# Eight strip buffers in place of two, and three slabs loaded at once, in a graph stack kernel

### What is the reference?

```python
def _gcn(x, A, W, b):
    Ah = A + 2.0 * jnp.eye(n)
    dn = rsqrt(Ah.sum(axis=1))            # guarded for zero degree
    return (dn[:, None] * Ah * dn[None, :]) @ (x @ W) + b

def _augment(A):
    Aa = A + I
    return Aa @ Aa * (1.0 - I)

def _topk_pool(x, A, p):
    score = jnp.tanh(x @ p / jnp.linalg.norm(p))
    vals, perm = jax.lax.top_k(score, k)  # k = half of the nodes
    return x[perm] * vals[:, None], A[perm][:, perm], perm

for i in range(1, DEPTH + 1):             # 2048 -> 1024 -> 512 -> 256 nodes
    A2 = _augment(A)
    x, A, perm = _topk_pool(x, A2, pool_w[i - 1])
    x = _bn(relu(_gcn(x, A, conv_w[i], conv_b[i])), bn_g[i], bn_b[i])
...
```

### Which lines change?

All eight strips of the second level get a buffer of their own, and ScalarE's wait for the store of strip rt - 2 is gone. Slabs 0, 1 and 2 are all issued ahead of the first strip's store; before, slabs 1 and 2 were issued ahead of strips 3 and 5.

```diff
-        nst = {1: [view(big, 88 + 4 * (rt % 2), [1024]) for rt in range(8)],
+        nst = {1: [view(big, kb, [1024]) for kb in (88, 92, 96, 100, 104, 108, 56, 60)],
                2: [view(big, 88 + 2 * rt, [512]) for rt in range(4)]}
...
                     sp.wait_ge(sem("two_out"), 32)
-                    slab_in(0)
+                    for n in range(3):
+                        slab_in(n)
                 for rt in range(TL[l]):
-                    if l == 1 and rt in (3, 5):
-                        slab_in(1 if rt == 3 else 2)
                     for q in range(QL[l]):
                         bk.wait_read(sp, f"nat{l}_{rt}_{q}")
                     sp.dma_start(a_dram[l][rt * P:(rt + 1) * P, :], nst[l][rt])\
...
             def natural(l, rt, q):
 
-                if rt >= 2 and q == 0 and l == 1:
-                    act.wait_ge(*at(f"a_out_{rt % 2}", l, 16 * (rt // 2)))
                 copy_out(f"nat{l}_{rt}_{q}", 0, nst[l][rt][:, q * CW[l]:(q + 1) * CW[l]],
                          aux(f"nat{l}_{rt}_{q}")[:, 0:CW[l]])
```

### What did one profiled run look like?

How to read it: one execution, slowest core, us unless ns; L and a number is a source line. 1 busy time by engine, 2 the same in 40 slices (tenths; PEclk the granted TensorE clock), 3 DMA queues, 4 the chain that set the end, 5 groups by cost and what they waited for, 6 DMA issues and landing times.

```text
span 713.5 us, 9724 instructions
## 1 busy us (share of the span) xinstructions
PE 681.5 (96%) x3517; PEld 369.7 (52%) x3517; DVE 252.0 (35%) x666; ACT 211.5 (30%) x418; POOL 168.8 (24%) x156
## 2 busy tenths in 40 slices
PE   8999999999998989999999999988999889999998
PEld 4565564465544656544444446545545444444445
DVE  4767776042469534100000001124212334254601
ACT  3876542122117734101000002325204341022401
POOL 2999920000104417221001000003400361000000
PEclk9999999999999999999999998899999999999999
DMA  9565369779980772596455013494573599097702
GB/s 326 191 229 178 117 254 404 285 237 353 335 79 2 270 320 89 119 246 172 93 137 147 29 30 134 154 333 159 201 259 111 179 375 381 1 383 277 283 1 59
DMA packets 90389, 141.48 MB, mean 198 GB/s; under 512 B 44152, under 2 KB 69648, under 8 KB 86512
## 3 DMA queue, kind: packets, MB, share of 16 engines
q1 hardware_dynamic: 82416, 109.65, 47.6%
q0 software_dynamic: 7936, 31.34, 12.2%
HBM read 103.44 MB, written 48.01 MB: 212 GB/s over the span
## 4 chain that ended last, share of the span: by engine, by line
PE 81%; DVE 7%; ACT 6%; DMA 4%; issue 2%; POOL 1%; SPq 0%; DVEq 0%; ACTq 0%; POOLq 0%
PE ps L1919 23%; PE ps L1612 17%; PE ps L1569 7%; PE ps L1502 5%; PE ps L1804 5%; PE ps L2003 4%; PE ps L1565 3%; PE ps L1735 3%; PE ps L1509 3%; PE ps L1753 2%; ACT mid L943 1%; DMA a_rows<-big 1%; PE ps L1527 1%; PE ps L1836 1%; DMA x_nat<-in_x 1%
## 5 line engine op out<-in xcount | busy, mean ns | idle before, releaser
L1919 PE MATMUL ps<-big 128*128 (+1 forms) x768 | 168.4, 382 | 2.6 <-DVE big L1400 2.6
L1612 PE MATMUL ps<-big,mid 128*128 128x512 f16 (+1 forms) x576 | 126.6, 379 | 1.7 <-DVE mid L1105 0.6
L1919 PEld LDWEIGHTS ps<-big 128*128 (+1 forms) x768 | 75.4, 98 | 93.3 <-issue 5.0
L1612 PEld LDWEIGHTS ps<-big,mid 128*128 128x128 f16 (+1 forms) x576 | 56.2, 98 | 68.0 <-issue 3.1
L802 ACT ACTIVATE mid<-ps 128x512 f32<-128x512 f32 (+2 forms) x41 | 22.9, 589 | 213.5 <-PE ps L1919 140.6
L1126 DVE SCALAR_TENSOR_TENSOR big<-ps,big 128x512 f16<-128x512 f32 x64 | 41.9, 686 | 22.7 <-ACT big L840 22.4
L1569 PE MATMUL ps<-mid 128*128 128x512 f32 x96 | 49.1, 594 | 0.0
L1509 PE MATMUL ps<-ident,ones 128*128 128x512 f16 x169 | 43.4, 397 | 3.5 <-POOL mid L654 2.5
L1527 PE MATMUL ps<-big 128*128 128x512 f16 x192 | 45.4, 379 | 0.0
L684 POOL TENSOR_TENSOR mid<-mid 128x2048 f32<-128x2048 f32 x10 | 45.3, 4528 | 0.0
L1424 DVE TENSOR_TENSOR mid<-mid 128x1024 f32<-128x1024 f32 (+1 forms) x6 | 6.8, 1137 | 105.1 <-POOL mid L704 105.1
(11 more groups left out here) (217 smaller groups left out, 791.7 us busy)
## 6 DMA issues: line engine op xcount, KB each, us to landing
big<-adjT_part SPq DMA_DIRECT2D x16, 2048.0 KB, 13.0
adjT_part<-big SPq DMA_DIRECT2D x8, 2048.0 KB, 22.5
mid<-in_adj SPq DMA_DIRECT2D x12, 1024.0 KB, 4.9
res<-in_adj SPq DMA_DIRECT2D x4, 1024.0 KB, 4.8
a1T_rows<-mid SPq DMA_DIRECT2D x8, 512.0 KB, 2.7
a_rows<-big SPq DMA_DIRECT2D x8, 512.0 KB, 3.0
mid<-row_scale_rows SPq DMA_DIRECT2D x2, 1024.0 KB, 7.6
x_nat<-in_x SPq DMA_DIRECT2D x4, 256.0 KB, 7.6
```

The costliest lines, as they stand in the source:

```text
L1612: ins = T.matmul(ps[:, q, :], xx[:, k, :], atp[j][:, k, q * 512:(q + 1) * 512], start=start and n == 0, stop=stop and n == len(pairs) - 1, ...
L1919: ins = T.matmul(ps[:, bk.bank(f"sel0_{c}_{half}"), :], sel_b[c % 3][jb][:, k, :], sel_l[jl][:, k, half * 512:(half + 1) * 512], start=sta ...
```

### What were the times without the change?

| what | us |
|---|---|
| time, median of 3 runs (lowest to highest) | 713.38 (712.5 to 713.84) |
| the profiled execution, its own time | 715.29 |
| span in the profile | 713.5 |
| PE busy in the span | 681.5 (96%) |
| ACT busy | 211.5 (30%) |
| DVE busy | 252.0 (35%) |
| POOL busy | 168.8 (24%) |

### What happened to the run time?

The kernel needs nearly the same time, 0.4% less.

| | before | after |
|---|---|---|
| time, median of 11 runs (lowest to highest) | 711.69 us (708.94 to 713.93) | 709.8 us (707.24 to 710.39) |
| ratio of the runs, after to before | | 0.996, 95% interval 0.9941 to 0.9978 |
| the profiled execution, its own time | 715.29 us | 709.98 us |
| span in the profile | 713.5 us | 708.2 us |

The ratio is a gain of 0.4%, about 2.85 us of 711.69 (1.6 to 4.2 by the interval); the two medians alone lie 1.89 us apart. With the eleven runs the median of before is 711.69 and not the 713.38 of the first three.

The account below looks back on a forecast made before the run. The prediction held that TensorE is not the limit here; waits for strip stores lie on the chain. Terms of 1.9 and 1.3 us sum to 3.2 us off 713.38, giving 710.2 us, 80% range 709.2 to 711.9.

Parts of the forecast that it names:

- The wait itself: Second level's first convolution: eight buffers end ScalarE's wait for a store, so VectorE goes on sooner after the statistics; 1.9 us saved.
- The clock: Second level's four score matmuls: with TensorE idle about 0.5 us the clock stays up, about 2.1 us for 3.39; 1.3 us.
- The starting point: Time of the kernel before, from which the forecast gain was taken: 713.38 us, the median of three runs.
- What follows shifts as a block: After the score matmuls: scores, ranks and gather move earlier together, as the gather waits for the permutation, not the last store.
- The slabs' order as harmless: Slab loads issued ahead of the first strip's store: no byte more moved, first slab needed only at about 470 us.
- the forecast's rival: Clock falls later, under filler product and gathered strips, 2.5 us; 5 MB of slabs delay the gather: about 715.0 us; slower 0.06.

### Why was the prediction right in its mechanism and off in its sizes?

The main cause of the gain: in the kernel before, ScalarE waits 6.98 us for a strip's store that stands in the queue behind a 2 MB slab, and the square root of the batch norm waits behind ScalarE's copies. With eight strip buffers nobody waits for the stores: the step behind the square root, the reciprocal, comes 1.91 us sooner after the statistics, and TensorE's pause before the score matmuls shrinks from 2.46 to 0.56 us, so that its clock stays up there. With the buffers alone, slabs loaded as before, the kernel took 708.42 us against 713.16 for the kernel before on the same chip (ratio 0.9945, 0.9919 to 0.997), and the stage from the batch statistics to the permutation fell from 18.24 to 14.88 us, as with the whole change (14.89).

- **The wait itself, forecast at 1.9 us: held.** From the statistics to the reciprocal it was 2.27 us before and 0.36 after, 1.91 us less, and in no kernel without a late wait more than 0.37. The store that was waited for took 9.48 us where an unhindered one took 2.6. The Trainium skill, in "DMA: Bandwidth & Descriptors", section "Queues, rings and completion order", says that each DMA engine consumes the descriptors of a ring in ring order; the traces agree, as the slowest store of each of the ten profiled executions, queued behind a slab, landed after 8.5 to 12.4 us.
- **The clock, forecast at 1.3 us as a steady gain: right in kind, wrong as one number.** The forecast took one profile's low clock and a pause of 2.46 us in TensorE for a fixed pair. The four score matmuls do run at full clock after the change and take 1.96 us (about 2.1 was forecast; from the 0.55 us each that it was read from, four make 2.2), and the stage from the reciprocal to the permutation is 1.44 us shorter in the profiled pair. With the pause of the kernel before filled with idle products, and ScalarE's 7 us wait left in place, the four took 1.96 us as well and the rest of the stage 14.52 us in place of 15.97: the clock's term does come by way of the pause. But its size is not fixed. A second execution of the kernel before lost 2.44 us to the clock, and the changed kernel with a pause of 2.71 us put back lost nothing in one execution and 1.52 us in the next (16.05 - 14.53). In the five executions with a pause of 2.46 us or more the clock fell at the scores in three; in the five with 0.56 us or less in none. Slab traffic beside the pause is not what decides: the clock stayed in one execution with 392 GB/s in the pause and fell in one with 18 GB/s. Nor does the moment in the span decide by itself: in three executions the pause lay between about 470.5 and 473.2 us, and the clock fell in one of them. What decides stays open.
- **The starting point, the term that put the forecast off: 1.7 us too high.** The 3.2 us of gain were taken off 713.38 us, the median of three runs. Eleven runs of the same kernel have 711.69 and reach from 708.94 to 713.93. So 710.2 us is 3.2 us under the three runs but only 1.5 us under the eleven, about half of the 2.85 us (0.4% of 711.69) that the ratio of the runs shows. That the median after the change, 709.8 us, lies so near to 710.2 is luck: the start was 1.7 us too high, and the medians moved by 1.89 us and not by 3.2. The spread comes in good part from ahead of the stage: in two executions of the kernel before, the first strip was copied at 453.82 and at 449.81 us, 4.0 us apart, while the convolution from there took 19.17 us in both. Ahead of it the granted clock was 0.50 over 440 to 450 us in the slower one, and 0.66 and then 1.00 over the two halves of that stretch in the other. Whole runs point the same way: of 25 further runs of the kernel before, the two with the highest mean clock (0.995) took 709.1 and 709.4 us, the two with the lowest (0.981 and 0.983) 715.6 and 715.1.
- **What follows shifts as a block: held.** The gather started 0.45 us after the permutation before and after the change, and from the permutation to the end of the span it was 222.27 and 222.14 us. It can fail: in one execution of the kernel with the filled pause the last strip's store took 4.76 us and the gather came 2.60 us after the permutation; a second execution had 0.46.
- **The slabs' order as harmless: held for the change, but it is not neutral.** With the early slabs alone and two buffers, the wait moved to strip 2 (6.49 us), the convolution grew by 1.06 us (to 20.23), and the time was 711.26 against 713.16 us (ratio 0.9986, 0.9966 to 1.0006). The slabs are 6 MB in all, not the 5 MB of the forecast's rival.
- **The rival, a clock that falls later and a gather that waits for crowded stores, about 715.0 us: did not come.** After the change the granted clock is 1.00 from 470 to 505 us, and no engine waits for a store. Of its sum only 2.5 us for the clock had a price. A clock that falls later did show, but in the kernel before: in its second execution eight filler products behind the scores took 3.60 us in place of 1.90.

### What carries over to other kernels?

When an engine reuses a staging buffer, ask what stands in the DMA queue ahead of the store that frees it, and what small work of that engine stands behind its wait: here a square root that everything waited for stood behind two copies. Reordering the loads only moved the wait, while enough buffers removed it, so if SBUF has room the buffers come first. Count a gain from TensorE's clock as a range and not as a number (here 0 to 2.44 us), and take the starting time from enough runs to see the kernel's own spread (here 708.94 to 713.93 us in eleven).

### What was not expected of the hardware?

- The same kernel (the changed one with ten filler products moved away from ahead of the scores), with the same 2.71 us pause of TensorE, kept the granted clock at 1.00 in one execution (the four score matmuls took 1.95 us) and lost it in another (3.49 us). The Trainium skill, in "TensorE: Matmul & The Clock Gate", section "What's actually happening", gives 1.2 GHz as the clock of an idle array; the traces agree with that level (0.50 over 475 to 480 us in a second execution of the kernel before), and show that at pauses of this length it is not sure to come.
- The price of a drop differs: 1.44, 1.52 and 2.44 us in the three executions that had one at the scores. In the dearest one it covered eight filler products, which took 3.60 us in place of 1.90.
- The last strip's store, 512 KB with no slab left ahead of it, took 2.6 us in nine of the ten profiled executions and 4.76 in one.
